# An attention block with a split-precision projection: where pair 3's first projection stands in TensorE's order

### What is the reference?

```python
h = _L0_tok_ref(x, L0_tok_W)
h = jnp.concatenate([h, txt], axis=1)
h = h + _L0_attn_ref(_layernorm(h, axis=-1), ...)
h = h + _L0_ffn_ref(_layernorm(h, axis=-1), ...)
...
# inside _L0_attn_ref
q = _branch(x, Wq, gq, bq)   # linear, batch norm, sigmoid
k = _branch(x, Wk, gk, bk)
v = _branch(x, Wv, gv, bv)
qk = _heads(q * k) * scale
v_h = _heads(v)
vv = jnp.einsum('bhnd,bhne->bhde', v_h, v_h)
out = jnp.einsum('bhnd,bhde->bhne', qk, vv)
out = out.transpose(0, 2, 1, 3).reshape(B, N, D)
return jnp.einsum('bnd,ed->bne', out, Wp) + bp
```

### Which lines change?

In TensorE's stream, the first chunk's projection of pair 3 (tiles 10 and 11, the last pair of text tiles) stands ahead of the second chunk's text mixing instead of between its text and its image mixing. The list that assigns PSUM banks is left as it was.

```diff
--- before.py
+++ after.py
@@ -683,8 +683,8 @@
             proj(1, 0)
             pe.wait_ge(w_proj_swapped, 16 * 4)
             proj(2, 0)
+            proj(3, 0)
             mix_text(1)
-            proj(3, 0)
             mix_image(1)
             for pair in range(4):
                 proj(pair, 1)
```

### What does the profiler show before the change?

The page is one execution under the profiler, slowest core; times in us unless marked ns, Lnnn a source line. Parts: engine busy times, 40 slices in busy tenths (PEclk is TensorE's granted clock), DMA queues, the critical chain, the costliest instruction groups (busy, mean ns, idle before and its releaser), DMA issues.

```text
span 125.3 us, 2541 instructions
## 1 busy us (share of the span) xinstructions
PE 121.2 (97%) x966; PEld 106.0 (85%) x966; DVE 97.2 (78%) x237; ACT 73.2 (58%) x115; POOL 57.7 (46%) x81
## 2 busy tenths in 40 slices
PE   7998999999999999999999999999999999999991
PEld 7976887888888797889987778888899899999990
DVE  0028698998969985769899999998899959995621
ACT  4001949999999367798247568886944647440000
POOL 1004303012110537179859999598939896300000
PEclk9999999999999999999999999999999999999999
DMA  4999993012000030000000000000001111012212
GB/s 124 297 391 399 409 415 137 5 40 46 0 0 3 5 83 6 0 0 5 0 0 0 0 0 8 0 3 0 5 0 42 42 42 31 16 55 71 84 50 81
DMA packets 4620, 9.06 MB, mean 72 GB/s; under 512 B 640, under 2 KB 2688, under 8 KB 4352
## 3 DMA queue, kind: packets, MB, share of 16 engines
q1 hardware_dynamic: 4608, 8.90, 20.3%
HBM read 6.80 MB, written 1.57 MB: 67 GB/s over the span
## 4 chain that ended last, share of the span: by engine, by line
PE 88%; DMA 7%; SPq 2%; DVE 0%; issue 0%; DVEq 0%
PE psum L436 20%; PE psum L496 18%; PE psum L442 11%; PE psum L585 9%; PE psum L594 9%; DMA embed<-embed_in 7%; PE psum L624 3%; PE psum L564 3%; PE psum L538 3%; PE psum L569 3%; PE psum L451 2%; PE psum L565 2%; PE psum L463 2%; PE psum L514 2%; SPq L388 1%; PE psum L523 1%
## 5 line engine op out<-in xcount | busy, mean ns | idle before, releaser
L436 PE MATMUL psum<-down_sign,gT_hi 128*128 128x256 f32 x96 | 23.6, 286 | 0.0
L436 PE MATMUL psum<-down_sign,gT_lo 128*128 128x256 f32 x96 | 23.3, 283 | 0.0
L814 ACT ACTIVATE gT_hi<-psum,columns 128x512 fp32r<-128x512 f32 x24 | 15.1, 688 | 7.8 <-PE psum L442 7.8
L436 PEld LDWEIGHTS psum<-down_sign,gT_lo 128*128 128x128 f32 x96 | 18.4, 191 | 0.1
L436 PEld LDWEIGHTS psum<-down_sign,gT_hi 128*128 128x128 f32 x96 | 18.3, 191 | 0.1
L1142 DVE SCALAR_TENSOR_TENSOR gT_lo<-psum,columns,gT_hi 128x512 fp32r<-128x512 f32 x24 | 16.9, 744 | 1.6 <-ACT gT_hi L814 1.5
L808 ACT ACTIVATE g<-psum,norm_rstd 128x1024 f32<-128x1024 f32 x12 | 13.4, 1115 | 6.1 <-PE psum L594 5.7
L1127 DVE BATCH_NORM_STATS2 g_stats<-g 128x6 f32<-128x512 f32 x24 | 15.2, 674 | 0.0
L772 ACT ACTIVATE act_qkv<-psum,bn_shift,bn_slope 128x512 f32<-128x512 f32 x18 | 12.7, 777 | 3.1 <-DVE bn_shift L1102 3.1
L1028 DVE BATCH_NORM_STATS2 norm_stats<-h 128x6 f32<-128x256 f32 x20 | 7.3, 413 | 9.0 <-DMA h<-text_in 8.9
L585 PE MATMUL psum<-up_sign,x2T_hi 128*128 128x512 f32 x48 | 13.9, 411 | 0.0
(11 more groups left out here) (110 smaller groups left out, 246.3 us busy)
## 6 DMA issues: line engine op xcount, KB each, us to landing
embed<-embed_in SPq DMA_DIRECT2D x6, 384.0 KB, 6.3
out<-h SPq DMA_DIRECT2D x12, 128.0 KB, 1.7
h<-text_in SPq DMA_DIRECT2D x2, 512.0 KB, 7.1
w_up<-w_up_in SPq DMA_DIRECT2D x1, 1024.0 KB, 9.6
w_down<-w_down_in SPq DMA_DIRECT2D x1, 1024.0 KB, 11.6
w_qkv<-w_qkv_in SPq DMA_DIRECT2D x1, 512.0 KB, 8.4
w_qkv<-w_qkv_in SPq DMA_DIRECT2D x1, 256.0 KB, 7.7
w_proj<-w_proj_in SPq DMA_DIRECT2D x1, 256.0 KB, 11.7
```

What stands on the lines that cost most here:

```text
L436: last = pe.matmul(dst, stationary, moving, start=(i == 0), stop=(i == len(pairs) - 1))
L814: act.activation(gT_hi[s % 2][:, c, :], full(("gT", c, order[s])), ACT.Copy, scale=ln_w[:, c:c + 1])\
```

### What were the times without the change?

| | before |
|---|---|
| median of 3 runs | 126.99 us (126.75 to 127.86) |
| the profiled execution | 127.07 us |
| its span in the trace | 125.3 us |
| TensorE matmul (PE) busy | 121.2 us (97%) |
| TensorE weight load (PEld) busy | 106.0 us (85%) |
| VectorE (DVE) busy | 97.2 us (78%) |
| ScalarE (ACT) busy | 73.2 us (58%) |
| GpSimd (POOL) busy | 57.7 us (46%) |
| granted TensorE clock | 1.00 |

### What happened to the run time?

About level: a run takes 0.47% more time than it did.

| | before | after |
|---|---|---|
| median of 10 runs | 127.03 us (126.36 to 127.86) | 127.70 us (127.28 to 128.40) |
| the profiled execution | 127.07 us | 127.39 us |
| its span in the trace | 125.3 us | 125.6 us |
| PE busy | 121.2 us (97%) | 121.4 us (97%) |
| DVE busy | 97.2 us | 97.0 us |

The ratio of the times is 1.0047, with a 95% interval of 1.0024 to 1.0070: about 0.6 us slower (127.03 x 0.0047), with 0.3 to 0.9 inside the interval.

A forecast was written before the change was run, and what follows sets the result against it. TensorE was taken to set the time where the change acts. +0.3 for the bank, -0.2 for the switch and +0.4 for the uncovered copies gave +0.5 us: 126.99 + 0.5 = 127.5 us, range 126.9 to 128.1.

The forecast's parts named there:

- the bank: Ahead of the moved projection, TensorE waits until about 54.75 for VectorE to finish with the bank's image part: +0.3 us.
- the saved switch: At the two mixings, one change from mixing to projection goes, whose first product costs 0.32 us, not 0.12: -0.2 us.
- the uncovered copies: Ahead of the second chunk's first projection, TensorE waits for copies of the mixed text that moved products covered: +0.4 us.
- TensorE carries a stall to the end: From the change onward TensorE sets the time, 88% of the chain's span, so a stall reaches the end almost whole.
- later waits: Behind the change, waits could shrink by the same half microsecond, leaving only the switch's 0.2 us gain: 126.8 us.
- VectorE as a second delay: VectorE gets its parts 1.1 to 1.2 us later, which could hold later residuals back and bring 128.1 us.

### Why was the prediction right, and which term was too small?

The prediction said 127.5 us, 0.5 us slower; the measured ratio of 1.0047 is 0.6 us. The traces were compared by the distance from the start of ScalarE's second group of query sigmoids, ahead of the change, to the first product of the feed-forward part, behind it: 11.35 us before and 12.13 after, 0.78 more. The prediction's sum had three terms, +0.3 for the bank, -0.2 for the saved switch and +0.4 for the uncovered copies; by the traces they are about +0.6, -0.35 and +0.5.

**TensorE carries a stall to the end: right.** It was busy without a break before, and the 0.78 us seen at the start of the feed-forward part are 0.81 at the last product of the kernel. The later waits did not shrink.

**The wait for the bank: right in kind, too small in size, and the main cause.** The moved projection writes into PSUM bank 4, whose former content, an attention part of the image, is read by VectorE until shortly before. The text mixing used to run during that read-out. The prediction's sum charged 0.3 us; it is 0.61 us. With the projection in a bank that had been read out some 0.9 us earlier, and the new order kept, the distance fell from 12.13 to 11.52 us and the time was 127.12 us against 127.15 before (ratio 1.0006, 0.9987 to 1.0025). The same kernel with two extra products in another wait had the distance 11.54, but took 127.49 us (ratio 1.0031, 1.0009 to 1.0053), so the size of this term rests on the traces. With the old order and half of the text mixing put into bank 4, the same wait cost 0.50 us of distance, and the ratio was 1.0031 (1.0012 to 1.0050).

The term was mis-sized because the stall was counted from the end of the product ahead (54.42 in the chain) to the end of the read-out (54.70). But products of 128x256 in a stream start 0.12 us apart while each is shown as 0.28 long, so TensorE could have started the next one before the end of the last. What a wait costs is read from start to start: 0.75 instead of 0.24. After the wait the second product comes 0.22 instead of 0.12 behind the first, which is 0.10 more. The Trainium skill, "TensorE: Matmul & The Clock Gate", section "What happens when you issue a matmul", says that the drain of one matmul overlaps the fill of the next, so that a stream does not pay it and an isolated one does; this trace agrees, with 0.28 us shown for one product and 0.12 from start to start. The ends of products are modelled in the profile, which is one more reason to count by starts.

**The uncovered copies and the saved switch: right in kind and in their net.** The prediction had +0.4 for the copies and -0.2 for going between the two shapes of product less often, together +0.2. The kernel of the new order whose projection has a free bank is 0.17 us behind the one before. By starts in its trace: the mixings run 1.50 us as one row (54.73 to 56.23 where two extra products follow them), so the next projection could have started at 55.24 + 1.50 = 56.74 and started at 57.03, 0.29 late; its low pair came 0.72 behind instead of 0.58, and ran 0.10 longer. That is 0.53 us of waiting. Against it about 0.35 us is saved: the projection starts 2.39 us behind the mark where the mixing of before started at 2.49, and from there both mixings and the projection would take 0.81 + 1.50 = 2.31 us, where they took 2.56 (54.35 to 56.91). Both terms were larger than predicted by about the same amount; that their net came out nearly right is in part luck. Two products put behind the mixings left the distance as it was (11.54 against 11.52), so this was idle time of TensorE.

**The prediction's clock times: nearer than its terms.** The first mark is 0.48 us earlier in after, so 0.48 is added here to its times. The moved projection was to start at 54.75 and started at 54.76; it was to end at 55.65, and the mixing behind it started at 55.67. So the moment of the bank wait was right, and only its price in the sum was wrong, with the saved switch too small in the other direction. From there the copies fall behind: the high products were to start near 57.3 and started at 57.45, the low ones near 58.0 and started at 58.18. ScalarE's copy of 512 columns takes 0.60 us in after, where the prediction took half of a pair that is shown as 1.09 long together. The projection was to end at 58.5 against 57.9 before, which is 0.6 and not the 0.5 of the sum.

**VectorE as a second delay: did not come.** The prediction feared that VectorE's later start would hold residuals back and bring 128.1 us. VectorE gets the first text part of the second chunk 1.31 us later behind the first mark (56.95 - 51.38 against 56.12 - 51.86), a little more than the 1.1 to 1.2 predicted. Its first residual starts 58.49 - 51.38 = 7.11 us behind the mark, where it was 58.01 - 51.86 = 6.15, so 0.96 later; but the feed-forward part starts only 0.78 later. VectorE had idle time ahead of the next transposed tile (0.46 us in before, 0.29 in after), which took up the rest.

**The main cause** of the measured loss is thus the bank wait, 0.61 of 0.78 us; the rest is the uncovered copies less what the joined mixings save. That the mixings stand together does not cost by itself: with the projection moved behind both of them, no wait for the copies was left, and 0.34 us of idle showed for yet another bank that was just being read out.

### What carries over to other kernels?

When work is moved ahead in an in-order engine, look at what its output buffer held before and when that is read out; here the inputs had been ready for long, and the bank alone cost 0.61 us. Look also at whose read-out the moved work used to cover: moving 0.72 us of products uncovered one wait where they had stood and met another where they went. The Trainium skill, "Perfetto Trace Analysis", section "Optimizing Tensor Performance", asks to rotate independent groups through the banks so that the reading of one overlaps the next group's products; the runs here agree, and add that a mere exchange of two banks, with the order untouched, cost 0.50 us because the new bank was read out a moment too late.

### What did the runs show of the hardware?

In these traces a wait of TensorE cost more than the idle time that the profile prints. Where the text mixing waited for bank 4 in the old order, 0.44 us of idle is printed and 0.50 us was lost. At the bank wait of the new order 0.35 us of idle is printed and 0.61 us was lost: the printed length of the product ahead hides 0.16 us (0.51 - 0.35), and the restart takes 0.10. Going from projection products (128x256) to mixing products (64x128) takes 0.33 us from the last pair's start where the next projection product takes 0.24, and coming back the second product is 0.22 or 0.23 behind the first, as after a wait. The 64 mixing products take 1.50 us in one row, and 1.03 + 0.62 = 1.65 us in two rows with a projection between and behind them. The time up to the first mark, where all these kernels are the same, differed by up to 0.7 us between profiled executions (51.38 to 52.07), as much as the effect under study; only distances between marks could be compared.
